# The carry of a linear-attention front: made and copied first in a step, with the state masked ahead of the low halves

### Which function is being tuned?

```python
x = x + 0.5 * ffn(layernorm(x))          # softmax attention (16 heads of 8) and a top-2 mixture of 8 experts
x = x + linear_attention(layernorm(x))   # the stage that the change touches
x = x + 0.5 * ffn(layernorm(x))          # the same weights again

def linear_attention(x):                 # x: 16 batches of 256 tokens of 128
    q = (x @ Wq.T).reshape(Bx, Lx, 16, 8); k = (x @ Wk.T).reshape(Bx, Lx, 16, 8)
    v = (x @ Wv.T).reshape(Bx, Lx, 16, 8)
    q = jax.nn.elu(q) + 1.0
    k = jax.nn.elu(k) + 1.0
    kv_cumsum = jnp.cumsum(jnp.einsum('blhd,blhe->blhde', k, v), axis=1)
    k_cumsum = jnp.cumsum(k, axis=1)
    out = jnp.einsum('blhd,blhde->blhe', q, kv_cumsum)
    denom = jnp.clip(jnp.einsum('blhd,blhd->blh', q, k_cumsum), 1e-06, None)
    return (out / denom[..., None]).reshape(Bx, Lx, 128) @ Wo.T
```

### What was edited?

In each step of the linear front, TensorE makes the carry of batch b-2 first, ahead of the values, queries and keys of batch b and the turn of batch b+2. ScalarE copies that carry first, ahead of the values' copy and the exponential. VectorE masks the state of batch b-1 ahead of the low half of queries and keys of batch b. No instruction is added or taken away.

```diff
@@ TensorE
             def front_step(ph, b):
+                if not ph["soft"] and b >= 2:
+                    front_carry(ph, b - 2, b % 2)
                 front_v(ph, b)
                 front_qk(ph, b)
                 if b + 2 < B:
                     front_turn(ph, b + 2)
-                if not ph["soft"] and b >= 2:
-                    front_carry(ph, b - 2, b % 2)
@@ ScalarE
             def front_step(ph, b):
+                if not ph["soft"] and b >= 2:
+                    carry_out(ph, b - 2)
                 v_high(ph, b)
                 if not ph["soft"]:
                     qk_exp(ph, b)
                     if b + 2 < B:
                         front_ht(ph, b + 2)
-                    if b >= 2:
-                        carry_out(ph, b - 2)
@@ VectorE
                 qk_elu(ph, b)
-                qk_low(ph, b)
                 if not ph["soft"] and b >= 1:
                     state_own(ph, b - 1)
+                qk_low(ph, b)
```

### What does the profiler show before the change?

The page is one execution under the profiler, slowest core; times in us unless marked ns, Lnnn a source line. Parts: engine busy times, 40 slices in busy tenths (PEclk is TensorE's granted clock), DMA queues, the critical chain, the costliest instruction groups (busy, mean ns, idle before and its releaser), DMA issues.

```text
span 1221.7 us, 33752 instructions
## 1 busy us (share of the span) xinstructions
PE 985.2 (81%) x11612; PEld 726.5 (59%) x11612; DVE 1000.7 (82%) x2199; ACT 804.4 (66%) x1282; POOL 605.2 (50%) x871
## 2 busy tenths in 40 slices
PE   2799999999639995666888876899999998399970
PEld 2567777777426664455455555577777776266650
DVE  6689999999858885765588875799999999478876
ACT  2669989899625554555565545698888898255550
POOL 4402777777836665210043331016777777556660
PEclk9999999999759998666898877999999999599995
DMA  3674334446023332343122103411111110123327
GB/s 104 204 240 127 116 118 123 122 120 170 23 55 89 88 89 68 114 134 99 57 60 71 52 19 112 148 37 46 55 50 41 47 54 22 52 75 88 89 62 212
DMA packets 146340, 111.58 MB, mean 91 GB/s; under 512 B 15664, under 2 KB 140848, under 8 KB 146224
## 3 DMA queue, kind: packets, MB, share of 16 engines
q1 hardware_dynamic: 124080, 78.70, 22.8%
q0 software_dynamic: 9088, 18.76, 4.7%
q10 hardware_dynamic: 13056, 12.59, 2.9%
HBM read 43.49 MB, written 59.82 MB: 85 GB/s over the span
## 4 chain that ended last, share of the span: by engine, by line
PE 29%; DVE 21%; issue 17%; POOL 14%; ACT 14%; DMA 3%; ACTq 1%; DVEq 1%; SPq 0%; POOLq 0%
POOL ys L1598 4%; PE banks L472 4%; ACT pf L775 4%; PE bank_pv L520 3%; PE banks L479 3%; POOL rs L1573 3%; DVE p_lo L1406 3%; ACT pf L929 3%; DVE pf L1413 2%; PE banks L476 2%; PE banks L457 2%; DVE x_all L1049 2%; PE banks L492 2%; PE banks L495 2%; POOL xs L1530 2%
## 5 line engine op out<-in xcount | busy, mean ns | idle before, releaser
L1103 DVE TENSOR_TENSOR p_lo<-pf,p_hi 128x1536 f16<-128x1536 f32 x128 | 225.1, 1759 | 5.4 <-ACT p_hi L792 5.2
L775 ACT ACTIVATE pf<-banks 128x1536 f32<-128x1536 f32 x128 | 185.3, 1447 | 45.3 <-PE banks L479 38.6
L1598 POOL DMA_INDIRECT ys<-y_out,dest x156 | 149.7, 959 | 117.7 <-ACT y_out L935 92.7
L1530 POOL DMA_INDIRECT xs<-n_all,slot x128 | 173.1, 1353 | 54.6 <-issue 36.0
L792 ACT CAST p_hi<-pf 128x1536 f16<-128x1536 f32 x128 | 189.2, 1478 | 2.0
L479 PEld LDWEIGHTS banks<-ident,negm 128*128 128x128 f16 x1536 | 117.8, 97 | 77.4 <-issue 0.6
L472 PE MATMUL banks<-qst,kst 96*128 96x512 f16 x384 | 146.4, 381 | 16.0 <-ACT pf L775 15.1
L1086 DVE TENSOR_REDUCE negm<-banks 128x4 f16<-128x1024 f32 x128 | 153.5, 1199 | 6.3 <-PE banks L457 6.0
L479 PE MATMUL banks<-ident,negm 128*128 128x128 f16 x1536 | 147.9, 218 | 0.0
L457 PE MATMUL banks<-kst,qst 96*128 96x128 f16 x1536 | 128.3, 219 | 0.0
L457 PEld LDWEIGHTS banks<-kst,qst 96*128 96x128 f16 x1536 | 107.9, 97 | 31.4 <-issue 0.6
(11 more groups left out here) (221 smaller groups left out, 2479.4 us busy)
## 6 DMA issues: line engine op xcount, KB each, us to landing
xs<-zeros SPq DMA_DIRECT2D x128, 130.0 KB
qk_d<-p_hi ACTq DMA_DIRECT2D x48, 256.0 KB, 2.1
x_nats<-xs SPq DMA_DIRECT2D x78, 130.0 KB
qst<-qk_d SPq DMA_DIRECT2D x192, 48.0 KB
kst<-qk_d SPq DMA_DIRECT2D x48, 192.0 KB
pf<-ys SPq DMA_DIRECT2D x32, 256.0 KB, 3.0
v_hl<-v_all SPq DMA_DIRECT2D x48, 136.0 KB
qk_d<-p_lo SPq DMA_DIRECT2D x96, 64.0 KB, 1.7
```

The costliest lines, as they stand in the source:

```text
L775: nc.scalar.activation(pf[:, g % 2, :, :, :].rearrange(flat), banks_t[:, :, :].rearrange("p a b -> p (a b)"), ACT.Exp, scale=HD ** -0.5).t ...
L1103: nc.vector.tensor_tensor(lo, pf[:, g % 2, :, :, :].rearrange(flat), hi, ALU.subtract)\
L1530: nc.gpsimd.indirect_dma_start(xs, bass.IndirectOffsetOnAxis(ap=slot[:, T * b + t, k:k + 1], axis=0), n2_all[:, T * b + t, :], None).then_ ...
L1598: nc.gpsimd.indirect_dma_start(ys, bass.IndirectOffsetOnAxis(ap=dest[:, t % YB, h:h + 1], axis=0), y_out[:, t % YB, h, :], None).then_inc( ...
```

### How fast was the old version?

| what | number |
|---|---|
| median of 3 runs (lowest, highest) | 1228.24 us (1222.32, 1228.6) |
| the profiled execution's own time | 1223.47 us |
| its span | 1221.7 us |
| linear front in it, first exponential to the last carry's copy | about 498.3 to 590.5 us |
| busy over the span: TensorE, VectorE, ScalarE | 81%, 82%, 66% |
| TensorE's granted clock over the span | 0.899 |
| granted clock 517.4 to 541 us, 541 to 566 us | 0.72, 0.57 |

### Faster or slower?

New time over old: 0.9939, so faster.

The kernel takes 1219.82 us (median of 9 runs, 1215.12 to 1220.8); the kernel before, on the same chip, 1226.3 us (median of 9, 1222.32 to 1231.84). The ratio is 0.9939, 95% interval 0.9916 to 0.9962: faster by 0.6%, some 7.5 us of 1226, between 4.7 and 10.3. Further down, one run of the kernel with VectorE's part alone (1257.94 us) and one of the kernel before beside it (1852.56 us) were in a slower state: the medians count them, the ratios leave them out.

What follows compares the result with a forecast made beforehand. VectorE bounds the five steps with adds; elsewhere ScalarE waits for the carry and TensorE for its copy. Gains of about 1.1 us, about 1 us and some 0.8 us sum to about 3 us, giving 1225.3 us, range 1220 to 1230.

Steps and rivals of the forecast that it cites:

- Steps with adds: Five linear-front steps limited by VectorE: masking the state in its gap cuts 6.68 us to 6.46, about 1.1 us in all.
- Steps without adds: Other linear-front steps: carry first ends the keys' turn's wait; 0.3 to 0.5 us each at low clock, nothing at high, about 1 us.
- The front's end: End of the linear front: TensorE waits 1.41 us for the masked state, of which some 0.8 us goes.
- The other side: Eleven steps after VectorE's adds: carry, values, queries and keys wait behind the elu, about 0.5 us more each, ending near 1233 us.

### Why was the prediction wrong?

The direction was right; the size was not. I forecast about 3 us and a time between 1220 and 1230, and gave a gain of over 0.5% a chance of 0.16; it came to 1219.82 us, 6.5 us below the kernel before in medians and, in the profile, 5.35 us within the linear front (from the start of its first elu to the attention behind it). Between the first elu and the last lie one step without a carry, five in which VectorE also adds the experts' outputs (steps with adds) and nine without adds.

**The main cause.** In each step the carry, its copy, the keys' turn, the state, the masking and the next carry follow one another over three engines. Before, the exponential waited for the carry (17.4 us over the front) and the keys' turn for the carry's copy (16.7 us), which came behind the exponential and another copy. Made and copied first, the carry is out of the way before the exponential, and both waits vanish (0 and 0.8 us); TensorE now waits 13.3 us for the masked state and ScalarE 7.8 us for the queries and keys. It takes all three engines. With TensorE's part taken back, the nine steps without adds need 46.73 us, as before the change (46.65), and with it 43.81. With VectorE's part taken back they need 59.33 us and the kernel 1237.04, where the kernel before takes 1226.05: a carry that is made first, but late, holds up everything behind it. With ScalarE's taken back they need 56.01 us and the kernel 1236.55; much of that is a lower clock, but at equal half clock (1.2 GHz) a step took 6.04 to 6.69 us there and 5.50 with the whole change.

**Steps with adds: right in size, incomplete in reason.** I said that VectorE sets these five steps and that masking the state in the gap in which it waits for ScalarE's high half turns 6.68 us into 6.46, about 1.1 us in all. They took 6.41 to 6.47 us and gave 1.07. But I put this down to the masking's place alone. With VectorE's order changed alone they took 33.73 us, no less than the 33.35 of before, as the masking waited for the state (1.09 us in the step read); with ScalarE's early copy in addition they took 32.28, with TensorE's early carry in its place 34.07. It is the early copy that has the state ready.

**Steps without adds: the step that failed.** I counted nothing at full clock (2.4 GHz) and 0.3 to 0.5 us at half clock, about 1 us in all; it was 0.33 and 0.67 us, and 2.84 us in all. At full clock I charged the copy of the carry with 0.3 us of ScalarE's loop and forgot to take off ScalarE's wait for the carry, which went at the same time. Timeline of ScalarE in a step at full clock, before:

```profile
572.37 0.25 ACT L698 COPY onehot<-banks 128x128 f32<-128x128 f32 x1
573.04 0.60 ACT L668 ACTIVATE pf<-banks 128x512 f32<-128x512 f32 x1 [0.42 <-PE bank_mx L343]
```

The same after, with the carry's copy (line 711) ahead of the values' copies (lines 693 and 698):

```profile
563.01 0.26 ACT L711 COPY n_all<-bank_mx 128x144 f32<-128x144 f32 x1
563.17 0.42 ACT L693 CAST v_all<-banks 128x256 f16<-128x256 f32 x1
563.46 0.26 ACT L698 COPY onehot<-banks 128x128 f32<-128x128 f32 x1
563.61 0.61 ACT L668 ACTIVATE pf<-banks 128x512 f32<-128x512 f32 x1
```

The exponential waited 0.42 us for the carry; from the start of the copy ahead of it to its own start it is now 0.15 us instead of 0.67. And the carry's copy, 0.26 us long, puts off the values' copy by only 0.16.

At half clock I counted waits alone. The keys' turn lost its whole wait of 1.31 us, but the carry now starts only 0.96 us after the elu's start, and TensorE's idle time in the step shown hardly fell: 1.57 us of 6.17 before (busy 4.60), 1.44 of 5.50 after (busy 4.06). What left the step is work. With the carry copied early, the keys' turn no longer waits until the next exponential is done, and turn and state come sooner: the same state's matmuls, 0.85 us of TensorE behind the elu of 545.33 before, stand ahead of that elu (543.23) after, while VectorE is still busy with the adds' step. State before:

```profile
545.97 0.85 PE L336 MATMUL bank_mx<-onehot,y 128*128 128x144 f32 x2 [0.36 <-ACT y L706]
```

The same state after:

```profile
541.13 0.51 PE L336 MATMUL bank_mx<-onehot,y 128*128 128x144 f32 x2 [0.99 <-ACT y L706]
```

A part is the clock, which I took as it was: about 0.6 of the 2.84 us, by an estimate from steps at either level; without TensorE's part the mean clock was the highest of all (0.79), and these steps gained nothing.

**The front's end: mis-sized.** I counted 0.8 of the 1.41 us that TensorE waits there for the masked state; 1.44 us came back, because the masking moved by that much: the carry starts 0.96 us after the last elu's start instead of 2.39.

**The other side.** I feared that TensorE, tied to VectorE's adds, would pay for the whole row in every step behind them. TensorE does wait so: 8.3 us ahead of the five carries that follow a step with adds. Three of the nine steps did get longer, by 0.78, 0.08 and 0.04 us. The 0.78 us are not the order's alone, as that step ran at full clock before and at half clock after; the second got longer at a higher clock (5.21 us at 0.60, 5.29 at 0.68). With the masking left late, TensorE stood up to 3.23 us before the carry and the kernel took 11 us more than before. With the masking first it is outweighed.

**The base.** I went from 1228.24 us, the median of 3 runs; 9 runs gave 1226.3. Of the 5.5 us between my 1225.3 and the measured time, 1.9 are that and 2.45 the front (5.35 against the 2.9 of my terms), of which 1.84 are the steps without adds. The rest is beyond what one profile resolves.

### What carries over to other kernels?

Where a small result goes round several engines once per step, follow the whole loop, and move its links on all engines together: a link moved to the head of one engine's row pays only if what it waits for was moved as well, and otherwise holds up everything behind it. An instruction moved earlier in a queue is early only if its input is; ask for each one what it would now wait for and what stands behind it. When an engine's loop gets a new term, look for the wait that the same move takes out of it.

### What did the runs show of the hardware?

The carry's two 128x144 matmuls together took 0.51 us at 2.4 GHz and 0.85 at 1.2.

The same TensorE work was granted quite different clocks in the one profiled execution of each kernel: a mean of 0.56 between the first and the last elu with ScalarE's part left out (the carry's copy late), 0.69 before, 0.76 with the whole change, 0.79 with TensorE's part left out (the carry late). Not all of that is the order's. The difference between 0.69 and 0.79 over the some 83 us from the first elu to the last is about 0.007 of the whole span, by estimate, and 13 runs of the kernel before on one chip were granted 0.900 to 0.907 over their spans, 13 on another 0.903 to 0.912. With the carry's copy late, all five runs lie lower, at 0.888 to 0.898. In the profiled one TensorE was busy 69.82 of 94.24 us between the two elus, and in six of its nine steps without adds the clock stayed at 1.2 GHz throughout; with the whole change it was busy 54.78 of 80.25. There the longer chain cost twice, by its waits and by the clock at which its matmuls ran.
